# Second-layer matmuls cut into 64-row halves and placed between the score tiles

## What was changed

The second layer's units are taken in pairs, for all but the last batch and the last two units before it. Each matmul of 128 rows becomes two of 64 rows: in the first two of a pair's four pieces the first unit uses rows 0 to 63 and the second unit rows 64 to 127, in the last two pieces they swap. A step whose only piece is such a one has two pairs of halves behind each of its four S and T pairs, instead of eight matmuls between the second and the third. The readers of a pair that ended with a step are placed so: VectorE reads the first of the two units ahead of the next step's first S tile, the second one behind it. The cut leaves out the parts of the diff that only adapt the model of the banks.

```diff
--- before.py
+++ after.py
@@ -94,8 +94,21 @@
     return SCALE_AT[which].get(c, (15, 40)[which])
 
 
+def in_pair(unit):
+
+
+    return unit[0] == "L1" and unit[1] < NB - 1 and not (unit[1:3] == (NB - 2, 1) and unit[3] >= KF - 2)
+
+
+def units_of(piece):
+    unit = piece[0]
+    return [unit, unit[:3] + (unit[3] + 1,)] if in_pair(unit) else [unit]
+
+
 def pieces_of(unit):
 
+    if in_pair(unit):
+        return [(unit, part) for part in range(4)] if unit[3] % 2 == 0 else []
     return [(unit, part) for part in range(2 if unit[0] in ("L1", "L2") else 1)]
 
 
@@ -138,6 +151,10 @@
     def deal(step, units, a_step=1):
         for i, piece in enumerate(piece for u in units for piece in pieces_of(u)):
             at[step + i // a_step].append(piece)
+
+    def deal_at(b, places, units):
+        for place, piece in zip(places, (piece for u in units for piece in pieces_of(u))):
+            at[b + place].append(piece)
 
     for c in range(1, NB):
         b = (c - 1) * BATCH
@@ -157,15 +174,10 @@
         deal(b + 20, hT_units(m, 1), 2)
         deal(b + 22, hidden_units("L0", m, 0), 2)
         if m < TAIL - 1:
-            deal(b + 26, hidden_units("L1", m, 0, range(1)))
-            for i, piece in enumerate(piece for u in hidden_units("L1", m, 0, range(1, 3)) for piece in pieces_of(u)):
-                at[b + 29 + 2 * i].append(piece)
-            deal(b + 36, hidden_units("L1", m, 0, range(3, KF)))
+            deal_at(b, (26, 27, 29, 31, 33, *range(35, 46)), hidden_units("L1", m, 0))
             deal(b + 47, hidden_units("L0", m, 1), 2)
             deal(b + 54, out_units(m, 0))
-            deal(b + 58, hidden_units("L1", m, 1, range(6)))
-            for i, piece in enumerate(piece for u in hidden_units("L1", m, 1, range(6, KF)) for piece in pieces_of(u)):
-                at[b + 71 + 2 * i].append(piece)
+            deal_at(b, (*range(58, 70), 71, 73, 75, 77), hidden_units("L1", m, 1))
             deal(b + 79, out_units(m, 1))
         else:
             deal(b + 26, hidden_units("L1", m, 0))
@@ -186,12 +198,24 @@
 
 def done_within(s):
 
-    return [u for u, part in DEALT[s][:-1] if ends_unit((u, part))] if 0 <= s < STEPS else []
+    return [u for piece in DEALT[s][:-1] if ends_unit(piece) for u in units_of(piece)] if 0 <= s < STEPS else []
 
 
 def done_behind(s):
 
-    return [u for u, part in DEALT[s][-1:] if ends_unit((u, part))] if 0 <= s < STEPS else []
+    return [u for piece in DEALT[s][-1:] if ends_unit(piece) for u in units_of(piece)] if 0 <= s < STEPS else []
+
+
+def smooth(s):
+
+
+    return len(DEALT[s]) == 1 and in_pair(DEALT[s][0][0])
+
+
+def pair_behind(s):
+
+    done = done_behind(s)
+    return done if len(done) == 2 else []
 
 
 def own_units(s):
...
@@ -636,12 +672,11 @@
                                  q_stack[row:end, r, half * 512:(half + 1) * 512],
                                  start=True, stop=True).then_inc(units.full_sem(unit), 1)
 
-            def scores_both(s, h):
-
-                for half in range(2):
-                    if s + T + LEAD < STEPS:
-                        scores(s + T + LEAD, h, half)
-                    scores_T(s, 1 - h, half)
+            def score_tiles(s, h, half):
+
+                if s + T + LEAD < STEPS:
+                    scores(s + T + LEAD, h, half)
+                scores_T(s, 1 - h, half)
 
             def head_bounds(unit):
 
@@ -763,6 +798,32 @@
                 if k == tiles - 1:
                     done.then_inc(units.full_sem(unit), 1)
 
+            crossings = [0]
+
+            def hidden_pair(first, second, part, quarters):
+
+
+                _, m, th, u = first
+                phase, ks = divmod(part, 2)
+                if part == 0 and quarters[0] == 0:
+                    units.wait_free(pe, first)
+                    units.wait_free(pe, second)
+                    crossings[0] += 2
+                elif part == 2 and quarters[0] == 0:
+                    pe.wait_ge(rows_crossed, crossings[0])
+                for k in range(4 * ks + quarters[0], 4 * ks + quarters[-1] + 1):
+                    if u == 0 and phase == 0:
+                        units.wait_read(pe, ("L0", m, th, k))
+                    for i in range(2):
+                        for side in range(2):
+                            unit = second if side != phase else first
+                            r = slice(ROWS * side, ROWS * (side + 1))
+                            done = nc.tensor.matmul(units.out(unit), w1[r, k, unit[3] * P:(unit[3] + 1) * P], h0T[r, i, k, :],
+                                                    start=phase == 0 and k == 0 and i == 0,
+                                                    stop=phase == 1 and k == KF - 1 and i == 1, skip_group_check=True)
+                            if k == KF - 1 and i == 1:
+                                done.then_inc(units.full_sem(unit) if phase == 1 else rows_crossed, 1)
+
             def ffn_out(unit, t):
                 _, m, th, i = unit
                 if t == 0:
@@ -790,6 +851,8 @@
                     transpose_h(unit)
                 elif unit[0] == "L2":
                     ffn_out(unit, part)
+                elif in_pair(unit):
+                    hidden_pair(*units_of((unit, part)), part, range(4))
                 else:
                     hidden(unit, part)
 
@@ -817,19 +880,24 @@
                 if kt == 0:
                     pe.wait_ge(max_loaded, (n + 1) * MAX_LOAD)
                 wait_stack(s + T + LEAD)
-                scores_both(s, 0)
-                for unit in own_units(s):
-                    if unit[0] == "O rows":
-                        o_rows(unit)
-                    else:
-                        max_rows_T(unit)
-                for unit, part in DEALT[s]:
-                    dense(unit, part)
-                if s > 0 and not DEALT[s]:
-                    weighted_v(s - 1, 0)
-                    if kt == 0:
-                        weighted_v(s - 1, 1)
-                scores_both(s, 1)
+                for i in range(4):
+                    score_tiles(s, *divmod(i, 2))
+                    if i == 1:
+                        for unit in own_units(s):
+                            if unit[0] == "O rows":
+                                o_rows(unit)
+                            else:
+                                max_rows_T(unit)
+                        if not smooth(s):
+                            for unit, part in DEALT[s]:
+                                dense(unit, part)
+                        if s > 0 and not DEALT[s]:
+                            weighted_v(s - 1, 0)
+                            if kt == 0:
+                                weighted_v(s - 1, 1)
+                    if smooth(s):
+                        piece = DEALT[s][0]
+                        hidden_pair(*units_of(piece), piece[1], (i,))
                 if s > 0 and DEALT[s]:
                     weighted_v(s - 1, 0)
                     weighted_v(s - 1, 1)
@@ -1270,11 +1338,17 @@
                 n, kt = divmod(s, T)
                 b, i = s // BATCH, s % BATCH
                 v = s + T + LEAD
-                if v < STEPS:
-                    for half in range(2):
+                for unit in pair_behind(s - 1)[:1]:
+                    dense(unit)
+                for half in range(2):
+                    if v < STEPS:
                         row_max(v, 0, half)
-                for unit in done_behind(s - 1):
-                    dense(unit)
+                    if half == 0:
+                        for unit in pair_behind(s - 1)[1:]:
+                            dense(unit)
+                if not pair_behind(s - 1):
+                    for unit in done_behind(s - 1):
+                        dense(unit)
                 for unit in own_units(s):
                     if unit[0] == "max rows":
                         split_max_rows(unit[1])
```

More of the change, by code:

```diff
@@ L225, in program_order @@
                 yield ("S", v, h, half), True, True, True
-    for s in range(STEPS + 1):
-        for h in range(2):
-            for half in range(2):
-                if s + T + LEAD < STEPS:
[L230 to L234, removed]
-                    yield u, False, False, True
-                for u in own_units(s) if s < STEPS else ():
-                    yield u, True, True, True
[L238 to L242, removed]
+    for s in range(STEPS):
+        for u in pair_behind(s - 1)[:1]:
+            yield u, False, False, True
+        for i in range(4):
+            h, half = divmod(i, 2)
+            if s + T + LEAD < STEPS:
+                yield ("S", s + T + LEAD, h, half), True, True, True
+            yield ("T", s, 1 - h, half), True, True, True
+            if i == 0:
+                for u in pair_behind(s - 1)[1:]:
+                    yield u, False, False, True
+            if i == 1:
+                if not pair_behind(s - 1):
+                    for u in done_behind(s - 1):
+                        yield u, False, False, True
```

(18 more changed lines are left out.)

## The program it belongs to

```python
# x: (8, 1024, 256) f32; 16 heads of 16
qkv = (x @ w_qkv.T + b_qkv)                      # q, k, v: (8, 16, 1024, 16)
q, k = rope(elu(q) + 1), rope(elu(k) + 1)
attn = softmax(einsum('bhnd,bhmd->bhnm', q, k) / 4)
y = einsum('bhnm,bhmd->bhnd', attn, v) + depthwise_conv3(v) + b_lepe
x = layernorm(x + y)
h = concat([x, -x])                              # 512 wide
h = 2 * relu(s0 * (h @ sign(k0)))                # 1024 wide, first layer
h = 2 * relu(s1 * (h @ sign(k1)))                # 1024 wide, second layer
h = s2 * (h @ sign(k2))                          # 256 wide
out = layernorm(x + h)
```

## Where the time went without the edit

| what | value |
|---|---|
| time, median of three runs | 2095.07 us |
| the profiled execution: its own time, its span | 2094.53 us, 2092.4 us |
| PE busy | 2043.8 us (98%) |
| DVE busy | 1685.7 us (81%) |
| ACT busy | 1489.0 us (71%) |
| POOL busy | 1013.3 us (48%) |
| chain that ended last: PE, DVE, ACT | 86%, 8%, 3% |
| of it the dense matmuls of L761, S tiles of L625, PV of L670 | 27%, 22%, 22% |
| L761 from h0T (second layer), count and mean of one | 2048, 380 ns |
| a row maximum of an S tile on DVE (L1032) | 682 ns |
| a low part of the second layer on DVE (L1104) | 682 ns |

### Its profile

How to read it: one execution, slowest core, us unless ns; L and a number is a source line. 1 busy time by engine, 2 the same in 40 slices (tenths; PEclk the granted TensorE clock), 3 DMA queues, 4 the chain that set the end, 5 groups by cost and what they waited for, 6 DMA issues and landing times.

```text
span 2092.4 us, 43715 instructions
## 1 busy us (share of the span) xinstructions
PE 2043.8 (98%) x17150; PEld 802.9 (38%) x17150; DVE 1685.7 (81%) x3094; ACT 1489.0 (71%) x2867; POOL 1013.3 (48%) x583
## 2 busy tenths in 40 slices
PE   5999999999999999999999999999999999999998
PEld 3132323343433434334343343434343343434355
DVE  8989988788887988888887888878888788888143
ACT  3399888766877678776787767777687766867642
POOL 2968287614757158462585328661475704300010
PEclk7699999999999999999999999999999999999999
DMA  5001210020010200021000200002001010000000
GB/s 199 20 17 47 72 24 31 22 72 13 15 37 31 80 16 16 30 77 42 9 27 27 89 22 17 29 16 99 12 17 37 29 62 17 17 9 29 1 21 21
DMA packets 40429, 76.87 MB, mean 37 GB/s; under 512 B 15024, under 2 KB 19488, under 8 KB 37280
## 3 DMA queue, kind: packets, MB, share of 16 engines
q1 hardware_dynamic: 34496, 49.97, 8.3%
q0 software_dynamic: 5184, 23.07, 3.0%
q10 hardware_dynamic: 544, 1.05, 0.1%
HBM read 46.27 MB, written 25.17 MB: 34 GB/s over the span
## 4 chain that ended last, share of the span: by engine, by line
PE 86%; DVE 8%; ACT 3%; issue 1%; SPq 0%; DMA 0%; POOL 0%; POOLq 0%; ACTq 0%
PE unit_banks L761 27%; PE unit_banks L625 22%; PE o_bank L670 22%; PE unit_banks L697 5%; PE unit_banks L774 5%; DVE maxima L1032 5%; ACT probs L855 2%; PE unit_banks L685 2%; PE unit_banks L635 2%; DVE hT L1101 1%; PE unit_banks L678 1%; ACT rows L943 0%; DMA lepe_rows<-in_b_v 0%; ACT work L897 0%; DVE rows L1161 0%
## 5 line engine op out<-in xcount | busy, mean ns | idle before, releaser
L1032 DVE TENSOR_REDUCE maxima<-unit_banks 128x1 f32<-128x512 f32 x2048 | 1302.5, 682 | 285.4 <-PE unit_banks L625 281.7
L855 ACT ACTIVATE probs<-unit_banks 128x512 f32<-128x512 f32 x2048 | 1115.5, 605 | 491.1 <-PE unit_banks L635 487.6
L625 PE MATMUL unit_banks<-k_stack,q_stack 48*128 48x512 f16 x2048 | 636.5, 388 | 6.2 <-DVE maxima L1032 2.7
L635 PE MATMUL unit_banks<-q_stack,k_stack 50*128 50x512 f16 x2048 | 634.0, 383 | 5.3 <-ACT probs L855 3.2
L670 PE MATMUL o_bank<-probs,v_pair 128*32 128x256 f32 x8192 | 565.3, 387 | 4.0 <-issue 4.0
L761 PE MATMUL unit_banks<-h0T,w 128*128 128x512 f16 x2048 | 480.2, 380 | 0.1
L1439 POOL TENSOR_TENSOR attn<-o_rows_sb,rden 128x256 f32<-128x256 f32 x63 | 39.2, 622 | 743.1 <-DVE rden L1045 739.5
L670 PEld LDWEIGHTS o_bank<-probs,v_pair 128*32 128x32 f32 x8192 | 207.0, 109 | 306.3 <-issue 206.0
L625 PEld LDWEIGHTS unit_banks<-k_stack,q_stack 48*128 48x128 f16 x2048 | 121.8, 94 | 433.2 <-issue 241.3
L761 PEld LDWEIGHTS unit_banks<-h0T,w 128*128 128x128 f16 x2048 | 188.6, 98 | 249.3 <-issue 55.6
L1104 DVE SCALAR_TENSOR_TENSOR h1T<-unit_banks,h1T 128x512 f16<-128x512 f32 x128 | 87.3, 682 | 77.9 <-ACT h1T L919 77.8
(11 more groups left out here) (151 smaller groups left out, 1677.8 us busy)
## 6 DMA issues: line engine op xcount, KB each, us to landing
rows<-in_x POOLq DMA_DIRECT2D x8, 1024.0 KB, 6.3
q_stack<-q_scratch SPq DMA_DIRECT2D x128, 64.0 KB, 2.0
k_stack<-k_scratch SPq DMA_DIRECT2D x128, 64.0 KB, 2.0
work<-in_xT SPq DMA_DIRECT2D x7, 1024.0 KB, 8.1
q_scratch<-parts POOLq DMA_DIRECT2D x14, 512.0 KB, 3.3
k_scratch<-parts POOLq DMA_DIRECT2D x14, 512.0 KB, 3.2
out<-rows SPq DMA_DIRECT2D x7, 1024.0 KB, 4.9
q_stack<-q_scratch SPq DMA_DIRECT2D x128, 32.0 KB, 1.9
```

Source lines behind the costliest of these rows:

```text
L625: nc.tensor.matmul(units.out(unit), q_stack[row:row + STACK, r, t * P:(t + 1) * P], k_stack[row:row + STACK, r, half * 512:(half + 1) * 51 ...
L635: nc.tensor.matmul(units.out(unit), k_stack[row:end, r, kt * P:(kt + 1) * P], q_stack[row:end, r, half * 512:(half + 1) * 512], start=True ...
L855: nc.scalar.activation(probs[:, 2 * (kt % 2) + h, half * 512:(half + 1) * 512], units.out(unit), ACT.Exp, scale=exp_regs[2 * (n % PAIRS) + ...
L1032: nc.vector.reduce_max(maxima[:, v // T % 2, h * T + t, half:half + 1], units.out(unit), AXIS_X)\
```

## Forecast, written ahead of the run

TensorE was taken to bound the stretch where the change acts. From 2095 us, 38 us saved at switches and 8 us given back at pair ends made 2065 us, with a range of 2046 to 2092 us.

## Measured

New time over old: 0.9982, so close to no change.

The changed kernel took 2092.9 us (median of 14 runs, 2090.13 to 2093.92), the kernel before beside it 2095.53 us: a ratio of 0.9982, 95% interval 0.9974 to 0.9989. It is faster by 0.18%, where 1.4% was forecast.

The account below looks back on a forecast made before the run.

Parts of the forecast that it names:

- A switch between 64-row pairs and full-height matmuls: In second-layer steps each switch costs about 0.09 us; removing two of four takes a step from 3.91 to 3.73 us.
- The rival: Alternating halves start 0.25 us apart, not 0.22: step 4.06 us, kernel about 2126 us; slower by over 0.2% given 0.14.
- 209 steps: Of 220 steps with paired second-layer pieces, 11 share a scale or bound unit; the other 209 save 38 us.
- Pair ends: Where both units end, VectorE's two low parts and four maxima exceed the step: 0.15 us stall at 55 ends, 8 us.

## Afterwards

### Why the prediction missed: the switches were counted in too many steps, and the banks were taken as nearly free

The forecast was 2065 us, 2046 to 2092; measured were 2092.9. The direction was right, the size was not: the change was forecast at 30 us and came to 3.

The main cause of the small net gain is this: 26 us were saved by fewer switches in 127 steps, and 23 us were spent again in the others, mostly as waits for PSUM banks.

- *A switch between 64-row pairs and full-height matmuls costs about 0.09 us, and a step with halves saves two, 0.18 us.* Right. An ordinary step went from 3.91 to 3.71 us, 26.2 us over 127 steps. With the halves all in one block between the second and third S/T pair the steps inside a run of halves still took 3.69 us, so it is the like height of neighbours that saves, not the spread. The Trainium skill, TensorEngine Tiling (Array Packing), section Key Properties, says that changing the tiling mode drains TensorE; the trace agrees, with 0.31 us from start to start at a switch against 0.22 us within a mode.
- *The rival, that alternating halves start 0.25 us apart.* Did not happen: 0.22 us, with three S/T or half pairs in 0.66 us.
- *209 steps save it.* Wrong, and the first step that failed. In 67 of the 209, the O rows or max rows transposes stand behind the second S/T pair. Before, they lay against the full-height block and shared its two switches; now they cut the 64-row stretch in two and bring both switches back. The 27 max rows steps inside a run of halves show it pure: 4.01 us before, 4.02 after, with 0.21 us from the transpose to the next matmul instead of 0.11. At the 0.206 us that the other steps saved, 67 steps are 14 us that were never saved. With the transposes placed ahead of PV, where TensorE switches anyway, 26 of those 27 steps fell by 0.10 us, so half of it came back.
- *Pair ends cost 0.15 us each, 8 us, because VectorE has 4.1 us to do in a 3.73 us step.* Wrong in size, and in mechanism for most of the steps. Beyond the 14 us, the steps with or beside a pair lost 27 us: 6.0 us in 15 steps with halves behind a pair end, 9.9 us in 28 O rows steps, 3.5 us in 39 max rows steps, 4.5 us in 26 steps without halves behind a pair end, 3.5 us in 36 steps without halves while a pair is held. With 43 us for 209 steps at 0.206 us, and 1 us gained in steps that no pair touches, that gives 43 + 1 - 14 - 27 = 3 us. What the change costs is PSUM banks: two are held by a pair, four while one pair is read and the next begins, out of seven.
- In a step with halves behind a pair end the second T tile was given the bank of the first and started 1.10 us behind it instead of 0.66, with two S tiles, the first T tile and four accumulating or unread units in the seven banks. Shortening both readings of the paired units to a quarter left these steps at 4.11 us; changing nothing but the bank that the tile gets brought them to 3.72 us and the kernel to 2085.6 us, with VectorE's work as it was. So VectorE's 4.1 us did not hold TensorE up there.
- In 14 of the O rows steps the O rows waited 0.29 us for the bank of the step's first S tile, and in 11 max rows steps the max rows did so too. With all halves in a block behind the O rows their wait was gone and the step fell from 4.66 to 4.49 us, but other steps lost more.

How far this is shown: for the steps with halves behind a pair end the bank as the cause is shown by that one edit, for the O rows by the moved block. In the 26 steps without halves behind a pair end the readings matter, as the forecast had it: with them cut to a quarter the 4.5 us that these steps had lost came back. Whether they cost there by VectorE's load or by banks that come free later stays open. In the 36 steps without halves while a pair is held, those short readings changed nothing; that the held banks are the cause is likely there, but not shown. The Trainium skill, TensorEngine Tiling (Array Packing), section Gotcha 1: PSUM Pressure, says that row tiling raises the pressure on PSUM since row tiles write to different banks. The trace agrees so far: a pair held two banks where one unit had held one, and an ordinary step behind a pair end took 4.17 us instead of 3.71 until the tile had another bank.

### What to carry to other kernels

Count what else sits in a stretch before multiplying a saving per step by the number of steps: a single transpose in the middle restored both switches. Where accumulators come in pairs that overlap with the next pair, write down who holds each bank at the changeover, and look at which tile gets the bank of which; a tile that takes the bank of one just written waits for its whole write and read. When banks are assigned by a model over the whole program, a local edit can move waits to other steps: placing the transposes ahead of PV won 12 us in 55 steps and lost 19 in others. So judge it by a table of all steps and not by the step it was made for, and look at the clock of a step before its time is put down to the edit: a single step at half clock took 3.4 us more.

### What the runs showed of the hardware

- Two 64-row f16 matmuls of 512 columns in different halves of the array start 3 to 4 ns apart and a pair every 0.22 us, though each has its own weight load of 0.09 us: twice as many loads and matmuls cost no time against the full-height matmuls, 0.217 us apart.
- The turn of a bank from one T tile to the next, through ScalarE's exponential of 0.60 us, took 1.10 us from start to start behind a pair end, and none in the changed kernel's trace is shorter.
- In every profiled execution but that with the short readings, the granted clock fell to 0.50 (1.2 GHz) for a few microseconds at one to three of the steps with a scale unit; which of these steps it hit differed. One of them, with waits of TensorE of 0.35 and 0.18 us just ahead of the fall, took 8.17 us, where the same step of the changed kernel took 4.75 at full clock.
- Six banks instead of seven cost this kernel 1.6%, though its ordinary steps did not change at all.
